# A decoder layer on eight cores: a full last tile of h, and a new order of all pieces of work

**Trace summary.** One profiled execution on the slowest core, in us unless ns is written; L12 is line 12 of the kernel. 1 busy time (PEld: TensorE's weight loads), 2 busy tenths in 40 slices (PEclk: granted clock), 3 DMA queues, 4 the chain that ended last, 5 costly groups with the idle time before them and its releaser, 6 DMA issues.

```text
span 265.6 us, 7995 instructions; the slowest of 8 cores (263.8 to 265.6 us)
## 1 busy us (share of the span) xinstructions
PE 223.5 (84%) x3146; PEld 154.5 (58%) x3146; DVE 212.6 (80%) x455; ACT 181.9 (68%) x404; POOL 176.3 (66%) x238
## 2 busy tenths in 40 slices
PE   0258796979699889979999899999999698987974
PEld 0245474756477656646666567776756455746552
DVE  1599999898989987798479978488888996758693
ACT  2659888687888487976669678777786937442420
POOL 6353694569967958838864977988779876770610
PEclk9999999799979999999999999999999769999999
DMA  3899800000000000000000000000000000000001
GB/s 93 218 266 276 242 9 0 2 2 0 2 2 0 6 1 2 2 0 2 2 22 2 2 2 2 21 5 21 2 2 0 2 0 4 22 22 0 2 20 40
DMA packets 8635, 8.81 MB, mean 33 GB/s; under 512 B 979, under 2 KB 7700, under 8 KB 8598
## 3 DMA queue, kind: packets, MB, share of 16 engines
q1 hardware_dynamic: 8598, 8.30, 11.1%
HBM read 7.25 MB, written 1.05 MB: 31 GB/s over the span
## 4 chain that ended last, share of the span: by engine, by line
PE 40%; DVE 20%; POOL 17%; issue 10%; ACT 8%; SPq 2%; DMA 2%; POOLq 1%; ACTq 0%; DVEq 0%
POOL probs_lo L449 5%; PE work L1844 4%; PE gu L1946 4%; PE work L1970 3%; PE pv L1919 3%; PE work L1827 3%; POOL mlp L413 3%; POOL mlp L410 3%; PE work L1808 2%; POOL mlp L431 2%; PE score L1868 2%; PE score L1907 2%; ACT probs L734 2%; PE work L1976 2%; PE gu L1950 2%
## 5 line engine op out<-in xcount | busy, mean ns | idle before, releaser
L449 POOL TENSOR_TENSOR probs_lo<-probs,probs_hi 128x512 f16<-128x512 f32 x64 | 76.1, 1206 | 21.4 <-ACT probs_hi L741 21.3
L734 ACT ACTIVATE probs<-score 128x512 f32<-128x512 f32 x64 | 36.1, 605 | 7.5 <-PE score L1907 6.7
L741 ACT ACTIVATE probs_hi<-probs 128x512 f16<-128x512 f32 x64 | 39.9, 640 | 1.0 <-PE pv L1926 0.8
L1946 PE MATMUL gu<-wgu,xqT 128*128 128x512 f16 (+1 forms) x84 | 20.1, 361 | 0.6 <-DVE mlp L1326 0.3
L1332 DVE TENSOR_REDUCE negmax_B<-score 128x8 bf16<-128x1024 f32 x16 | 19.2, 1219 | 1.2 <-PE score L1877 1.2
L1332 DVE TENSOR_REDUCE negmax_A<-score 128x8 bf16<-128x1024 f32 x16 | 19.1, 1218 | 1.1 <-PE score L1877 1.1
L410 POOL TENSOR_TENSOR mlp<-mlp 128x704 f32<-128x704 f32 x7 | 11.7, 1672 | 11.4 <-ACT mlp L674 11.4
L410 POOL TENSOR_TENSOR xqy<-xqy,xc 128x256 f32<-128x256 f32 x7 | 5.1, 726 | 15.4 <-DVE xc L1253 15.4
L693 ACT ACTIVATE hqT<-work 128x512 f16<-128x512 f32 (+1 forms) x16 | 7.6, 490 | 9.9 <-PE work L1957 9.8
L1970 PE MATMUL work<-wd,hqT 128*128 128x256 f16 (+1 forms) x96 | 12.8, 273 | 1.8 <-DVE outt L1413 0.8
L1323 DVE SCALAR_TENSOR_TENSOR th<-th,gu 128x256 f32<-128x256 f32 (+1 forms) x21 | 8.3, 396 | 7.4 <-ACT th L727 7.4
(11 more groups left out here) (264 smaller groups left out, 722.8 us busy)
## 6 DMA issues: line engine op xcount, KB each, us to landing
out<-outt SPq DMA_DIRECT2D x8, 128.0 KB, 1.7
ctxt<-ctx SPq DMA_DIRECT2D x1, 896.0 KB, 14.0
xt<-x SPq DMA_DIRECT2D x1, 768.0 KB, 9.3
mlp<-w_down SPq DMA_DIRECT2D x1, 704.0 KB, 11.0
mlp<-w_gate SPq DMA_DIRECT2D x1, 640.0 KB, 8.1
mlp<-w_up SPq DMA_DIRECT2D x1, 640.0 KB, 11.0
raw_qk_A<-wqk_a SPq DMA_DIRECT2D x1, 512.0 KB, 5.9
raw_qk_B<-wqk_b SPq DMA_DIRECT2D x1, 512.0 KB, 9.8
```

The source lines that it names most:

```text
L449: nc.gpsimd.tensor_tensor(probs_lo[:, p, :], probs[:, p, :], probs_hi[:, p, :], ALU.subtract).then_inc(sem("probs_lo"), 1)
L734: nc.scalar.activation(probs[:, p, :], score[p], ACT.Exp).then_inc(sem("probs"), 1)
L741: nc.scalar.activation(probs_hi[:, p, :], probs[:, p, :], ACT.Copy).then_inc(sem("probs_hi"), 1)
L1946: nc.tensor.matmul(out2, xqT[b % 2][:, 0, k, :], wgu[:, wx, k, :, c0:c1], start=(k + wx == 0), stop=False)
```

**Timings so far.**

| | before |
|---|---|
| median of 3 runs | 267.55 us (267.38 to 284.17) |
| profiled execution, its own time | 267.35 us |
| span of its slowest core | 265.6 us (all cores 263.8 to 265.6) |
| PE busy | 223.5 us, 84% |
| DVE busy | 212.6 us, 80% |
| ACT busy | 181.9 us, 68% |
| POOL busy | 176.3 us, 66% |
| chain that ended last, by engine | PE 40%, DVE 20%, POOL 17%, issue 10%, ACT 8% |

**Reference program.**

```
x = x + proj(softmax(q k^T / 4 + bias, causal) v)          # L/A: 16 heads of 16, on layernorm(x)
x = x + Wo  (softmax(q k^T / 4, mask)          v)          # B: q from layernorm(x), k and v from ctx
g = fp4(layernorm(x)) @ fp4(w_gate).T ; u = fp4(layernorm(x)) @ fp4(w_up).T
h = silu(g) * u                                            # C/E: 128 x 704
x = x + fp4(h) @ fp4(w_down).T                             # fp4: scale = max|16 values| / 6, nearest of 15 values
```

**Change tried.** The last tile of h is now columns 576 to 703 (128 of them, the first 64 of which lie in tile 4 too), and the down weights against those first 64 are zeroes, written once by GpSimd; the down weights of columns 640 to 703 sit in rows 64 to 127 of the tile.

```diff
+        TAIL0 = P - FTAIL
+        def tile_columns(k):
+            return slice(k * P, (k + 1) * P) if k < FULL else slice(FF - P, FF)
...
             return tiles, [(bank[:, 0, :], lambda part: wd[:, part, i, :]),
-                           (bank[0:FTAIL, 1, :], lambda part: wd[0:FTAIL, part, i + 1, :])]
+                           (bank[TAIL0:P, 1, :], lambda part: wd[TAIL0:P, part, i + 1, :])]
...
+            nc.gpsimd.memset(wd[0:TAIL0, :, FULL, :], 0.0).then_inc(sem("wd_clear"), 1)
...
             def transpose_h(b, g, tiles):
                 for m, k in enumerate(tiles):
-                    w = min(P, FF - k * P)
-                    last = nc.tensor.transpose(bank[0:w, m * P:(m + 1) * P], hq[:, k * P:k * P + w], ident[:, :])
+                    last = nc.tensor.transpose(bank[:, m * P:(m + 1) * P], hq[:, tile_columns(k)], ident[:, :])
...
             def down(b, tiles):
+                if b == 0:
+                    pe.wait_ge(sem("wd_clear"), 1)
...
-                            w = min(P, FF - k * P)
                             for wx in range(2):
-                                nc.tensor.matmul(bank[:, 0:D], hqT[0:w, 0, k, :], wd[0:w, wx, k, :], start=(k + wx == 0), stop=False)
+                                nc.tensor.matmul(bank[:, 0:D], hqT[:, 0, k, :], wd[:, wx, k, :], start=(k + wx == 0), stop=False)
```

The order of the calls is new on PE, ACT, DVE and GpSimd, and so are the order and the banks in `USES` (the order of the score banks, `SCORES`, stays). The end of the list of PE, from the attention of the last sequence on:

```diff
             D_gate_up(5, 0)
             B_mT(7)
             open_scores_B(7, 1)
+            E_down(3)
             scores_B(7)
+            E_hT0(4)
+            D_gate_up(5, 1)
+            E_hT1(4)
             B_v(7)
-            D_gate_up(5, 1)
-            E_down(3)
-            E_hT0(4)
             D_gate_up(5, 2)
+            E_down(4)
+            C_xqT(6)
             values_B(7, 0)
-            E_hT1(4)
             vlow_B(7, 0)
-            E_down(4)
             values_B(7, 1)
             values_B(7, 2)
-            values_B(7, 3)
-            C_xqT(6)
             vlow_B(7, 1)
             vlow_B(7, 2)
+            D_gate_up(6, 0)
+            values_B(7, 3)
             vlow_B(7, 3)
-            D_gate_up(6, 0)
             C_attT(7)
```

The end of the list of GpSimd; `round_x`, `round_h`, `nmC` and `rsqrt_C` behind it keep their order:

```diff
             remainder_B(7, 0)
+            round_x(6, 0)
             remainder_B(7, 1)
             remainder_B(7, 2)
-            round_x(6, 0)
-            remainder_B(7, 3)
             round_x(6, 1)
             round_x(6, 2)
+            remainder_B(7, 3)
             round_h(5, 0)
             round_h(5, 1)
...
             nmC(7)
             round_h(5, 2)
             rsqrt_C(7)
```

More of the change, by code:

```diff
@@ L292, in pieces_of @@
             bank = gu[:, :].rearrange("p (k r) -> p k r", k=2)
[L293 to L296, removed]
+            tiles = [(mlp[DOWN][:, m * FF + tile_columns(i + k).start:m * FF + tile_columns(i + k).stop],
+                      bank[:, k, m * P:(m + 1) * P]) for m in range(KT) for k in range(2)]
+            if i + 1 < FULL:
                 return tiles, [(bank, lambda part: wd[:, part, i:i + 2, :])]
             return tiles, [(bank[:, 0, :], lambda part: wd[:, part, i, :]),
-                           (bank[0:FTAIL, 1, :], lambda part: wd[0:FTAIL, part, i + 1, :])]
+                           (bank[TAIL0:P, 1, :], lambda part: wd[TAIL0:P, part, i + 1, :])]
         block = stack.enter_context(nc.Block())
@@ L858, in row_once @@
                 nc.scalar.activation(row[:, :, :], rowf[:, :, :], ACT.Copy).then_inc(sem("row_ready"), 1)
+            ident_once()
+            normalise_L(0)
             weight_leading(1)
-            normalise_L(0)
+            take_bias(0)
             weight_leading(0)
-            weight_leading(2)
[L864 to L872, removed]
+            L_xnT(0)
+            take_bias(2)
+            take_bias(4)
+            normalise_L(1)
+            take_bias(6)
+            L_v(0)
+            L_xnT(1)
+            take_bias_q(0)
+            weight_leading(2)
             take_bias_q(1)
@@ L875, in _ @@
             take_bias_q(3)
-            L_v(0)
+            L_q(0)
+            L_k(0)
             weight_leading(3)
-            L_k(0)
-            L_xnT(1)
             magnitude_batch(GATE)
-            weight_leading(4)
             L_mT(0)
             row_once()
+            normalise_L(2)
+            weight_leading(4)
             L_q(1)
+            bp_once()
+            exps_A(0, 0)
             L_k(1)
-            exps_A(0, 0)
             exps_A(0, 1)
@@ L894, in _ @@
             leading_A(0, 2)
-            normalise_L(2)
+            L_xnT(2)
+            leading_A(0, 3)
             B_v(0)
-            leading_A(0, 3)
-            B_k(0)
[L899 to L905, removed]
+            magnitude_batch(UP)
+            normalise_L(3)
+            L_k(2)
+            L_mT(1)
+            weight_leading(5)
+            exps_A(1, 0)
+            B_k(0)
+            leading_A(1, 0)
             exps_A(1, 1)
             exps_A(1, 2)
-            L_k(2)
             exps_A(1, 3)
-            leading_A(1, 0)
+            A_attT(0)
+            leading_A(1, 1)
             L_q(2)
-            leading_A(1, 1)
             leading_A(1, 2)
[L914 to L919, removed]
             leading_A(1, 3)
             take_piece(0)
+            L_v(2)
+            L_xnT(3)
+            sqA(0)
+            L_mT(2)
+            normalise_A(0)
+            exps_A(2, 0)
             B_yT(0)
+            exps_A(2, 1)
             L_q(3)
-            exps_A(2, 0)
-            exps_A(2, 1)
             leading_A(2, 0)
             exps_A(2, 2)
+            exps_A(2, 3)
             B_q(0)
-            exps_A(2, 3)
+            A_attT(1)
+            take_piece(1)
             leading_A(2, 1)
-            A_attT(1)
             magnitude_batch(TAILS)
@@ L934, in _ @@
             leading_A(2, 2)
+            normalise_L(4)
+            sqA(1)
+            B_mT(0)
+            L_xnT(4)
             leading_A(2, 3)
[L936 to L939, removed]
             exps_B(0, 0)
@@ L943, in _ @@
             exps_B(0, 3)
+            leading_B(0, 0)
+            leading_B(0, 1)
             L_v(3)
-            leading_B(0, 0)
             L_k(3)
-            leading_B(0, 1)
+            take_piece(2)
+            normalise_A(1)
             leading_B(0, 2)
-            take_piece(2)
-            L_xnT(4)
+            B_k(1)
             magnitude_batch(DOWN)
-            B_k(1)
             L_mT(3)
-            normalise_A(1)
+            leading_B(0, 3)
+            B_yT(1)
             A_attT(2)
-            leading_B(0, 3)
-            take_piece(3)
-            B_yT(1)
+            normalise_L(5)
             exps_A(3, 0)
+            B_v(1)
             exps_A(3, 1)
+            leading_A(3, 0)
+            B_q(1)
             exps_A(3, 2)
-            leading_A(3, 0)
-            B_v(1)
-            B_q(1)
             exps_A(3, 3)
-            take_piece(4)
+            L_k(4)
             leading_A(3, 1)
             leading_A(3, 2)
-            L_k(4)
-            normalise_L(5)
             C_attT(0)
-            leading_A(3, 3)
             L_q(4)
+            take_piece(3)
+            A_ctxT(2)
             sqA(2)
             B_mT(1)
-            A_ctxT(2)
             sqC(0)
+            take_piece(4)
+            leading_A(3, 3)
             L_xnT(5)
+            L_v(4)
             take_piece(5)
@@ L981, in _ @@
             exps_B(1, 1)
+            exps_B(1, 2)
+            B_k(2)
+            exps_B(1, 3)
             leading_B(1, 0)
-            exps_B(1, 2)
-            exps_B(1, 3)
-            L_v(4)
+            take_piece(6)
             leading_B(1, 1)
+            A_attT(3)
+            leading_B(1, 2)
             B_v(2)
-            take_piece(6)
-            leading_B(1, 2)
-            A_attT(3)
+            leading_B(1, 3)
             take_piece(7)
             normalise_A(2)
-            B_k(2)
-            leading_B(1, 3)
             L_mT(4)
-            B_yT(2)
             take_piece(8)
             C_xqT(0)
+            exps_A(4, 0)
+            B_yT(2)
+            exps_A(4, 1)
+            leading_A(4, 0)
+            tanh_chunk(0, 0)
+            C_attT(1)
             sqA(3)
[L1000 to L1003, removed]
             exps_A(4, 2)
+            B_q(2)
             exps_A(4, 3)
-            C_attT(1)
-            B_q(2)
+            tanh_chunk(0, 1)
             leading_A(4, 1)
-            tanh_chunk(0, 1)
+            normalise_L(6)
             leading_A(4, 2)
+            L_xnT(6)
             leading_A(4, 3)
-            normalise_A(3)
-            L_q(5)
             tanh_chunk(0, 2)
             sqC(1)
-            B_yT(3)
-            normalise_L(6)
+            normalise_A(3)
+            A_ctxT(3)
+            L_q(5)
             B_mT(2)
             exps_B(2, 0)
-            L_xnT(6)
             exps_B(2, 1)
             exps_B(2, 2)
-            A_ctxT(3)
+            B_yT(3)
             exps_B(2, 3)
@@ L1151, in _ @@
             sqA(7)
+            A_ctxT(7)
+            B_mT(6)
+            exps_B(6, 0)
+            C_attT(5)
```

(267 more changed lines are left out.)

449 lines of the change are left out of this document (212 added, 237 removed), and 24 rows, old and new, of the table USES.

**After the run.** New time over old: 0.9725, so faster.

| | before | after |
|---|---|---|
| median | 267.96 us (4 runs) | 260.39 us (4 runs, 259.55 to 261.29) |
| ratio after to before | | 0.9725, 95% interval 0.9679 to 0.9772 |
| profiled execution / its span | 267.35 / 265.6 us | 260.38 / 258.6 us |
| PE / DVE / ACT / POOL busy, us | 223.5 / 212.6 / 181.9 / 176.3 | 221.3 / 206.7 / 182.7 / 177.6 |

The change made the kernel 2.75% faster; 266.0 us was predicted, with a range down to 261.5. One run of before, 284.17 us, fell in a slower state of the chip and is left out of the ratio: the other three have a mean of 267.8 us, the four of after 260.4, a difference of 7.4 us.

What follows compares the result with a forecast made beforehand. Loads and bias work were taken to bound the kernel to about 20 us, PE to 200, a serial chain from 232.11 to the end. 267.55 - 1.6 (order) + 0.1 = 266.0 us, range 261.5 to 270.5.

Steps and rivals of the forecast that it cites:

- The tile was said to be free: Last tile of h and down weights: 64-row products 274 ns, 128-row 273 ns; a full tile adds at most some 0.2 us.
- The serial end: Last 33 us, from rounding h of sequence 5 at 232.11 us: chain through ACT, GpSimd, DVE, PE; order counted as 0.
- about a seventh: Share of PE's 11 us idle time in 50 to 150 us that the better order was estimated to win, 1.6 us.
- TensorE was called the fullest engine from 20 to 200 us: Middle of three stages, after loads and bias work and before the serial chain: PE said to be the fullest engine.
- most of what is filled ends up at the stretch where TensorE is full: Idle time filled in 50 to 150 us mostly ends up at the full stretch, where PE's work is the same.
- The strongest way to the slower side: Last attention: sequence 6's transposes ahead on PE and ACT; if rounded x is late, end moves some 6 us, to 274.
- the mean's slot: Serial end: sequence 7 gets its mean only at 237.43 us, behind the rounding of h of sequence 5.

**Why the prediction was wrong.**

The main cause of the 7.4 us is the new order of the first 97 us. With the new lists of calls up to the first gate and up product and the old ones behind, the kernel took 260.54 us, against 260.39 for the whole change and 267.6 before; the full tile alone took 266.8. Of that gain 2.4 us come from the first 30 us (the start alone made new: 264.43 us, against 266.8 with the tile alone) and 3.9 us from 30 to 97 us.

The largest piece of that second part is GpSimd's queue. In the old order GpSimd stood idle early and had its work in one lump later: it was busy for 14.25 of 25 us in 30 to 55 us and for 21.78 of 25 in 55 to 80, where the new order has 19.88 and 21.42. From the scores of the first cross-attention to those of the self-attention of sequence 3 (65 to 79 us before) it took 13.0 us with the tile alone, as a mean of the eight cores, and takes 10.4 after. With 5 us of GpSimd's work left out of the old order it took 10.6, and the kernel 2.1 to 2.6 us less; left out of the new order, the same work brought 0.2 to 0.5 us.

Point by point:

- The tile was said to be free. Right within 0.8 us: with the tile alone the ratio was 0.9969, and three kernels with it and one or two small moves in the lists were at 1.000.
- The serial end, from the rounding of h of sequence 5 on, was counted as 0. Right: that rounding and the end of the span both come about 7 us earlier, and with the old order kept for everything behind 97 us the time was the same (260.54 against 260.39 us).
- The order was given 1.6 us, "about a seventh" of 11 us in which TensorE stood idle between 50 and 150 us. This is the step that failed, in size and in place: the order brought 6.3 us or more. Of those 11 us 2.8 went, not 1.6. And the first 50 us were left out, where TensorE stands idle for 19.8 us before and 16.6 after, and where nearly half of the lead arises (3.0 us by the maxima of sequence 2, at 50.43 us before, and 4.3 by its scores, at 55.84). The share of a seventh had no row behind it.
- TensorE was called the fullest engine from 20 to 200 us. The prediction's own row says otherwise for 50 to 100 us: VectorE was busy for 45.55 us and TensorE for 43.39. And being full does not tell which engine makes the others wait: between the first cross-attention and the self-attention of sequence 3 that was GpSimd, which the prediction did not look at there.
- It was said that most of what is filled ends up at the stretch where TensorE is full. Wrong: TensorE has the same work there, but it starts it earlier. The lead was 7.3 us at the scores of the fifth self-attention (103.71 us before, 96.44 after) and 7.0 us at the end.
- The strongest way to the slower side (the transposes of sequence 6 ahead of the last attention hold it up until it passes the mean's slot, 274 us) did not come. The last scores came 5.4 us earlier than before where those of sequence 6 came 8.5 us earlier, so 3 us of lead are spent around the pieces moved ahead of them (with the old order behind 97 us both came 6.3 us earlier). But the mean of sequence 7 still stands directly behind GpSimd's rounding of h of sequence 5 and comes 6.8 us earlier.

Two first explanations fell as well, and both were read straight from a list of waits. Moving the one mean for which ScalarE waited 2.6 us brought nothing (ratio 0.9998): two waits for GpSimd's next results took its place. Moving the bias work of the start on two engines brought nothing either (0.9996): TensorE then waited 5.0 us for the bias of q.

The clock of TensorE is a part of the loss, about 1 us of it between the first cross-attention and the self-attention of sequence 3. With the tile alone TensorE stood still three times between 67 and 73 us, for 0.59, 0.68 and 0.87 us, and the clock fell at the end of the third. The same product of bias and identity then starts 0.43 us after the one before it at 73 us, and 0.22 us at 76 us (timeline of PE):

```profile
68.23 1.85 PE L1873 MATMUL score<-bias_q,identb 128*128 128x512 bf16 x4 [0.59 <-ACT probs L739]
...
70.84 0.40 PE L1882 MATMUL score<-khl_A,qm_A 32*128 32x128 f16 x16 [0.68 <-ACT khl_A L698]
...
72.58 0.61 PE L1891 MATMUL score<-biasT,ident 128*128 128x512 f16 x1 [0.87 <-DVE negmax_A L1337]
...
73.40 0.63 PE L1891 MATMUL score<-biasT,ident 128*128 128x512 f16 x1
73.83 0.63 PE L1892 MATMUL score<-biasT,ident 128*128 128x512 f16 x1
...
76.22 0.38 PE L1891 MATMUL score<-biasT,ident 128*128 128x512 f16 x1
76.44 0.38 PE L1892 MATMUL score<-biasT,ident 128*128 128x512 f16 x1
```

These are its two levels, 1.2 and 2.4 GHz. The Trainium skill, "TensorE: Matmul & The Clock Gate", Part 1, says that an idle array runs at the lower level and that activity lifts it; the trace agrees, with the fall at the end of the third stop and the upper level back at 76 us, with TensorE at work since 72.58. In the run of before the granted clock in this stretch was 0.87 on five of the eight cores, which took 13.3 to 13.5 us for it, and 1.00 on the other three, which took 11.7 to 12.3. After the change all eight had 1.00 and took 10.4 us. So the fall costs 1 us or more where it comes, and without any fall the old order still took 1.3 to 1.9 us longer.

What stays open: GpSimd's queue explains the stretch between the first cross-attention and the self-attention of sequence 3, 2.4 of the 3.9 to 4.7 us between 30 and 97 us. The rest lies in two stretches which the cut of GpSimd's work left nearly as they were: from the scores of sequence 1 to those of the first cross-attention (23.4 us with the tile alone, 22.0 after) and from the self-attention of sequence 3 to that of sequence 4 (25.0 and 24.1). No run isolated which moved calls made them shorter. The trace says what GpSimd had waited for before its lump (3.48 us for ScalarE's high part of the probabilities, 2.96 us for a sum of VectorE), but no run moved the calls of those engines alone in this stretch. Which of the changed lists makes the 2 us of the start is open too, and so is what share of the gain comes from VectorE's instructions being shorter (last section).

**What to carry to other kernels.**

Where several engines run fixed lists against each other, look per stage for an engine that is idle first and full right after it: its early idle time is what a better order can use, and the idle time of TensorE alone, in a window that leaves out the start, did not show it here. A single wait in a profile is not a price: moving the one call that ended it only uncovered the next ones in the same queue here, so test a queue by taking work out of it, in both orders. And a lead won early is kept through a stretch in which one engine is full, since that stretch only begins earlier.

**What the runs showed of the hardware.**

VectorE was busy for 5.9 us less after the change (212.6 to 206.7 us on the slowest core; 211.3 to 206.6 as a mean of the eight) with the same 455 instructions. A few of them differ a lot, among the most this one (timeline of DVE, before and then after):

```profile
40.96 1.80 DVE L1350 TENSOR_SCALAR maskt<-maskt 128x1024 f32<-128x1024 int32 x1
```
```profile
39.91 0.68 DVE L1355 TENSOR_SCALAR maskt<-maskt 128x1024 f32<-128x1024 int32 x1
```

Before, GpSimd was at work at that moment, from 39.29 to 42.21 us, in a two-input operation; after, it stood idle from 39.79 to 40.96:

```profile
39.29 2.92 POOL L431 TENSOR_TENSOR mlp<-mlp,wc 128x1280 f32<-128x1280 f32 x1
```
```profile
36.88 2.91 POOL L436 TENSOR_TENSOR mlp<-mlp,wc 128x1280 f32<-128x1280 f32 x1
40.96 1.16 POOL L446 TENSOR_TENSOR split_p_B<-raw_p_B,split_p_B 128x512 f16<-128x512 f32 x1 [1.16 <-ACT raw_p_B L659]
```

The Trainium skill, "GPSIMD Engine Reference", section "Key points", says that GpSimd shares its SBUF interfaces with VectorE and that VectorE's instructions in a 2-port mode or with two SBUF inputs contend with it. The trace agrees, if this instruction with its one input ran in such a mode, which the profile does not say: it took 1801 ns beside GpSimd's work, to 42.76 us, 0.55 after GpSimd's operation had ended, and 681 ns without it. The reduction of the same 1024 columns that follows takes 1221 and 1220 ns, with GpSimd idle beside it before and at work after. No run took the overlap away by itself, so this is read from two traces and not shown by an experiment. It means that an order can change durations, and not only waits.
